# Spline-weight feed-forward on eight cores: tap products two cells ahead, coefficient pieces through two alternating PSUM banks, activation reload in parts

### Which function is being tuned?

```python
# layer 0: x + LN(attention(LN(x))), then x + LN(ffn(LN(x)))
w = spline_reconstruct(control_points, out_size, in_size)   # cubic Catmull-Rom,
# one control point per 128.9 weights, weights [out,in] in row order
gate_w = spline_reconstruct(gate_cp, 8192, 2048)
up_w = spline_reconstruct(up_cp, 8192, 2048)
down_w = spline_reconstruct(down_cp, 2048, 8192)
gate = einsum('bsh,ih->bsi', hidden, gate_w)
up = einsum('bsh,ih->bsi', hidden, up_w)
inter = silu(gate) * up
return einsum('bsi,hi->bsh', inter, down_w)
```

### Which lines change?

In the gate/up stage, (1) `tap_products(i + 2)` is issued after the second scatter of step i, where `tap_products(i + 1)` stood ahead of the first one. (2) A cell's coefficients are made in 12 pieces (256, 256 and 128 columns) where there were 8 of 320; the left and the right result of a piece share one PSUM bank, and the pieces alternate between two banks, so that a piece waits for the masked copy of the piece two before it. (3) The reload of the first group's activations is issued one part for each basis load, in steps 15 to 22, where all 8 parts followed one basis load.

```diff
--- before.py
+++ after.py
@@ -715,14 +715,11 @@
             act_ld = [ring(f"act_ld{g}_", 8) for g in range(2)]
             scat = ring("scat", 4)
 
-            def load_act(y, g):
-
-                for i in range(4):
-                    y.wait_ge(scat[i], 16 * 16 * (g + 1))
-                for i in range(8):
-                    y.dma_start(out=AP(acts[g], i * 8 * 512, [[acts[g].shape[1], 128], [512, 8], [1, 512]]),
-                                in_=AP(act_d[g], i * 1024 * 512, [[512, 128], [128 * 512, 8], [1, 512]])
-                                ).then_inc(act_ld[g][i], 16)
+            def load_act(y, g, i):
+
+                y.dma_start(out=AP(acts[g], i * 8 * 512, [[acts[g].shape[1], 128], [512, 8], [1, 512]]),
+                            in_=AP(act_d[g], i * 1024 * 512, [[512, 128], [128 * 512, 8], [1, 512]])
+                            ).then_inc(act_ld[g][i], 16)
 
             with contextlib.ExitStack() as gc:
                 coef = big
@@ -738,8 +735,7 @@
                 pg = [gc.enter_context(nc.psum_tensor(f"pg{i}", [128, 512], F32)) for i in range(2)]
                 pu = [gc.enter_context(nc.psum_tensor(f"pu{i}", [128, 512], F32)) for i in range(2)]
                 pz = [gc.enter_context(nc.psum_tensor(f"pz{i}", [128, 512], F32)) for i in range(2)]
-                pl = gc.enter_context(nc.psum_tensor("pl", [128, 512], F32))
-                pr = gc.enter_context(nc.psum_tensor("pr", [128, 512], F32))
+                pw = [gc.enter_context(nc.psum_tensor(f"pw{i}", [128, 512], F32)) for i in range(2)]
                 gb_ld, gt_ld = ring("gb_ld", 2), ring("gt_ld", 2)
                 td_ev, z_mm, z_ev, c_mm, l_ev, r_ev, b_mm, s_ev, a_ev = sems(
                     "td_ev", "z_mm", "z_ev", "c_mm", "l_ev", "r_ev", "b_mm", "s_ev", "a_ev")
@@ -747,10 +743,12 @@
                 def tiles(g):
                     return 5 if g < NG - 1 else 4
 
-                def piece(g, k):
-
-                    mt, w, half = k // 4, k // 2 % 2, k % 2
-                    return mt, w, 320 * half
+                NP = 12
+
+                def piece(k):
+
+                    mt, w, third = k // 6, k // 3 % 2, k % 3
+                    return mt, w, 256 * third, 256 if third < 2 else 128
 
                 def home(g, mt, w, c0):
                     return ((g * GMT + mt) * 2 + w) * GROWS + c0
@@ -762,17 +760,20 @@
                             g = i % NG
                             if i >= 2:
                                 y.wait_ge(z_mm, 2 * (i - 1))
-                                y.wait_ge(c_mm, 8 * min(i - 1, NG))
+                                y.wait_ge(c_mm, NP * min(i - 1, NG))
                             y.dma_start(out=gb[i % 2][:, :], in_=g_basis_d[g, :, :]).then_inc(gb_ld[i % 2], 16)
                             if i < NG:
                                 if i >= 2:
                                     y.wait_ge(td_ev, i - 1)
-                                    y.wait_ge(r_ev, 8 * (i - 1))
+                                    y.wait_ge(r_ev, NP * (i - 1))
                                 y.dma_start(out=gtap[i % 2][:, :], in_=g_tap_d[g, :, :]).then_inc(gt_ld[i % 2], 16)
                                 y.dma_start(out=gpow[i % 2][:, :], in_=g_pow_d[g, :, :]).then_inc(gt_ld[i % 2], 16)
                                 y.dma_start(out=gmsk[i % 2][:, :], in_=g_mask_d[g, :, :]).then_inc(gt_ld[i % 2], 16)
                             if i == NG + 2:
-                                load_act(y, 0)
+                                for k in range(4):
+                                    y.wait_ge(scat[k], 16 * 16)
+                            if NG + 2 <= i < NG + 10:
+                                load_act(y, 0, i - NG - 2)
                         for i in range(8):
                             y.wait_ge(act_ld[0][i], 16)
 
@@ -781,7 +782,7 @@
                         def tap_products(g):
                             p.wait_ge(gt_ld[g % 2], 48 * (g // 2 + 1))
                             if g >= 2:
-                                p.wait_ge(c_mm, 8 * (g - 1))
+                                p.wait_ge(c_mm, NP * (g - 1))
                             p.tensor_tensor(gtd[g % 2][:, :].rearrange("p (m r) -> p m r", m=GMT),
                                             gtap[g % 2][:, :].rearrange("p (m r) -> p m r", m=GMT),
                                             AP(gpow[g % 2], 0, [[GROWS, 128], [0, GMT], [1, GROWS]]),
@@ -795,30 +796,30 @@
                                                  in_=at[n % 4][:, :], in_offset=None).then_inc(scat[n % 4], 16)
 
                         tap_products(0)
+                        tap_products(1)
                         n = 0
                         for i in range(2 * NG):
-                            if i + 1 < NG:
-                                tap_products(i + 1)
                             for rt in range(tiles(i % NG)):
                                 scatter(n)
                                 n += 1
+                                if rt == 1 and i + 2 < NG:
+                                    tap_products(i + 2)
 
                     @blk.tensor
                     def _(t):
                         def weights(g, k):
-                            mt, w, c0 = piece(g, k)
-                            n = 8 * g + k
+                            mt, w, c0, nw = piece(k)
+                            n = NP * g + k
                             if k == 0:
                                 t.wait_ge(td_ev, g + 1)
                                 t.wait_ge(gb_ld[g % 2], 16 * (g // 2 + 1))
-                            td = gtd[g % 2][64 * w:64 * w + 64, mt * GROWS + c0:mt * GROWS + c0 + 320]
+                            if n >= 2:
+                                t.wait_ge(r_ev, n - 1)
+                            td = gtd[g % 2][64 * w:64 * w + 64, mt * GROWS + c0:mt * GROWS + c0 + nw]
                             lr = gb[g % 2][64 * w:64 * w + 64, 2048 + mt * 256:2304 + mt * 256]
-                            if n >= 1:
-                                t.wait_ge(l_ev, n)
-                            t.matmul(pl[:, 0:320], lr[:, 0:128], td, start=True, stop=True, tile_position=(64 * w, 0))
-                            if n >= 1:
-                                t.wait_ge(r_ev, n)
-                            t.matmul(pr[:, 0:320], lr[:, 128:256], td, start=True, stop=True,
+                            t.matmul(pw[n % 2][:, 0:nw], lr[:, 0:128], td, start=True, stop=True,
+                                     tile_position=(64 * w, 0))
+                            t.matmul(pw[n % 2][:, 256:256 + nw], lr[:, 128:256], td, start=True, stop=True,
                                      tile_position=(64 * w, 0)).then_inc(c_mm, 1)
 
                         def project(i, q):
@@ -839,7 +840,7 @@
                             g = i % NG
                             if rt == 0:
                                 t.wait_ge(z_ev, 2 * (i + 1))
-                                t.wait_ge(r_ev, 8 * min(i + 1, NG))
+                                t.wait_ge(r_ev, NP * min(i + 1, NG))
                             if n >= 2:
                                 t.wait_ge(a_ev, n - 1)
                             for w, acc in ((0, pg), (1, pu)):
@@ -852,7 +853,7 @@
 
                         for q in range(4):
                             project(0, q)
-                        for k in range(8):
+                        for k in range(NP):
                             weights(0, k)
                         n = 0
                         for i in range(2 * NG):
@@ -860,19 +861,21 @@
                                 combine(i, rt, n)
                                 n += 1
                                 if rt < 4 and i + 1 < NG:
-                                    weights(i + 1, 2 * rt)
+                                    weights(i + 1, 3 * rt)
+                                    weights(i + 1, 3 * rt + 1)
                                 if rt < 4 and i + 1 < 2 * NG:
                                     project(i + 1, rt)
                                 if rt < 4 and i + 1 < NG:
-                                    weights(i + 1, 2 * rt + 1)
+                                    weights(i + 1, 3 * rt + 2)
 
                     @blk.scalar
                     def _(s):
                         def left(g, k):
-                            mt, w, c0 = piece(g, k)
-                            s.wait_ge(c_mm, 8 * g + k + 1)
-                            c0 = home(g, mt, w, c0)
-                            s.copy(coef[:, c0:c0 + 320], pl[:, 0:320]).then_inc(l_ev, 1)
+                            mt, w, c0, nw = piece(k)
+                            n = NP * g + k
+                            s.wait_ge(c_mm, n + 1)
+                            h0 = home(g, mt, w, c0)
+                            s.copy(coef[:, h0:h0 + nw], pw[n % 2][:, 0:nw]).then_inc(l_ev, 1)
 
                         def features(i, mt, done):
                             s.wait_ge(z_mm, 2 * i + mt + 1)
```

(25 more changed lines are left out.)

### What did one profiled run look like?

How to read it: one execution, slowest core, us unless ns; L and a number is a source line. 1 busy time by engine, 2 the same in 40 slices (tenths; PEclk the granted TensorE clock), 3 DMA queues, 4 the chain that set the end, 5 groups by cost and what they waited for, 6 DMA issues and landing times. The chain is left out here.

```text
span 2528.8 us, 25109 instructions; the slowest of 8 cores (2509.9 to 2528.8 us)
## 1 busy us (share of the span) xinstructions
PE 1846.4 (73%) x7680; PEld 701.8 (28%) x7680; DVE 829.3 (33%) x1212; ACT 676.3 (27%) x1156; POOL 301.0 (12%) x305
## 2 busy tenths in 40 slices
PE   2289999999957776777766951366666967899874
PEld 1234444444411111111112420212222322333331
DVE  6712222222223444334341047633332322211205
ACT  3200000000024343333432112233333433444433
POOL 0000000000000000000000000033333442311203
PEclk9999999999967777777777975578888988999997
DMA  4466544454220000000004535433326464323226
GB/s 151 124 70 73 81 78 73 73 86 73 55 76 25 34 17 34 17 34 34 17 17 61 73 111 205 157 109 117 115 99 199 146 189 135 98 79 88 83 96 241
DMA packets 143229, 230.32 MB, mean 91 GB/s; under 512 B 10112, under 2 KB 113152, under 8 KB 135680
## 3 DMA queue, kind: packets, MB, share of 16 engines
q1 hardware_dynamic: 65792, 163.69, 19.6%
q0 software_dynamic: 77312, 65.03, 15.5%
HBM read 211.90 MB, written 50.33 MB: 104 GB/s over the span
## 5 line engine op out<-in xcount | busy, mean ns | idle before, releaser
L408 PE MATMUL pq<-x2T,wq 128*128 128x512 bf16 x2560 | 555.9, 380 | 17.5 <-DMA wq<-wqkvT 17.3
L408 PEld LDWEIGHTS pq<-x2T,wq 128*128 128x128 bf16 x2560 | 250.9, 98 | 322.2 <-issue 22.8
L559 ACT ACTIVATE pT<-psc 128x512 bf16<-128x512 f32 x384 | 229.2, 598 | 318.4 <-PE psc L532 318.3
L532 PE MATMUL psc<-qall,kb 128*128 128x512 bf16 x384 | 174.3, 470 | 71.3 <-DVE attnout L568 51.8
L426 DVE TENSOR_SCALAR kst<-pq,bqkvsb 128x512 bf16<-128x512 f32 x128 | 96.1, 751 | 346.0 <-PE pq L408 346.0
L585 DVE TENSOR_TENSOR pT<-pT,cmasksb 128x512 bf16<-128x512 bf16 x256 | 108.8, 425 | 290.6 <-ACT pT L559 290.3
L1072 PE MATMUL py<-dzs,dcoef 128*128 128x512 bf16 x704 | 185.6, 386 | 1.2 <-DVE xyE L1136 1.2
L499 PE MATMUL pav<-pT,vT 128*128 128x512 bf16 x384 | 169.6, 442 | 0.0
L497 PE MATMUL prow<-pT,onessb 128*1 128x512 bf16 x384 | 164.4, 428 | 5.4 <-DVE pT L585 1.8
L559 ACT ACT_TABLE_LOAD x1 | 1.3, 1283 | 601.5 <-PE psc L532 601.5
L793 POOL DMA_INDIRECT act_d<-gact,idxsb x128 | 124.5, 972 | 252.4 <-DVE gact L923 234.8
(11 more groups left out here) (89 smaller groups left out, 1746.0 us busy)
## 6 DMA issues: line engine op xcount, KB each, us to landing
wq<-wqkvT POOLq DMA_DIRECT2D x24, 1024.0 KB, 13.7
gb<-g_basis SPq DMA_DIRECT2D x26, 640.0 KB, 4.5
xt<-x_row SPq DMA_DIRECT2D x16, 1024.0 KB, 5.0
kvbuf<-kst SPq DMA_DIRECT2D x128, 128.0 KB, 2.2
db<-d_basis SPq DMA_DIRECT2D x32, 480.0 KB, 3.5
gtap<-g_tap SPq DMA_DIRECT2D x13, 640.0 KB, 5.2
kb<-kvbuf SPq DMA_DIRECT2D x16, 512.0 KB, 3.7
vb<-kvbuf SPq DMA_DIRECT2D x16, 512.0 KB, 4.7
```

What stands on the lines that cost most here:

```text
L408: mm = t.matmul(pq[tix][:, :], wq[w % 2][:, hc * 256 + (oc % 2) * 128:hc * 256 + (oc % 2) * 128 + 128], x2T[:, hc * S + tg * 512:hc * S + ...
L532: t.matmul(psc[c % 4][:, :], kb[h % 2][:, c * 128:c * 128 + 128], q_all[:, h * TPC + ts * 512:h * TPC + ts * 512 + 512], start=True, stop= ...
L559: s.activation(pT[ts][:, c * 512:c * 512 + 512], psc[c % 4][:, :], AF.Exp, bias=0.0, scale=SCALE).then_inc(p_exp, 1)
```

### How long did it take before?

| | us |
|---|---|
| time, median of 3 runs | 2531.4 (2529.95 to 2532.47) |
| the profiled execution, its own time | 2530.37 |
| its span, slowest core | 2528.8 |
| spans of the eight cores | 2509.9 to 2528.8 |
| PE busy in the span | 1846.4 (73%) |
| DVE, ACT, POOL busy | 829.3, 676.3, 301.0 |

### Faster or slower?

Change in run time: -4.0%.

The kernel takes 2432.43 us (median of 4 runs, 2426.78 to 2442.60) against 2531.93 us before; the ratio is 0.9603, 95% interval 0.9559 to 0.9648. The forecast was 2446 us. Some executions of these kernels ran slower, at a lower clock on one half of the chip; every time and ratio told here is of the others.

What follows compares the result with a forecast made beforehand. TensorE was taken to set the first pass's pace, standing once per cell for the next tap product. The terms 58 + 12 + 20 - 2 - 3 = 85 us gave 2446 us, 8 times in 10 between 2428 and 2470.

Steps and rivals of the forecast that it cites:

- The wait goes: First pass: TensorE's 12 waits for the next cell's tap product, 58.2 us, lie on the path and nearly all go.
- The clock comes back: First pass: matmuls at the lower clock after each of 12 stops cost 1 us a stop, 12 us in all gained.
- The pieces: First pass: 12 pieces through two alternating banks bring little; nothing counted as gained, 3 us lost at the start.
- the longer start of 12 pieces: Start of the first pass: 12 pieces where there were 8 were to cost 3 us.
- the wait in the tile: First pass: TensorE waits for the masked copy 40 times, 14.1 us; a tile's third piece still waits for the first's copy.
- The reload in parts: Basis load no longer stands behind 8 MB: the longest basis wait, 19.7 us, vanishes, counted as 20 us gained.
- contention: Reload parts and scatters running beside each other, below rates already seen: 2 us lost.
- The other side: First pass: half-microsecond waits in every tile bring the lower clock, over 1 us more per 64 tiles, about 2540 us; slower: 0.03.

### Why was the prediction right on the time, and wrong on three terms of it?

The main cause of the measured outcome is the tap product two cells ahead. Moved alone, it took the kernel from 2530.0 to 2464.1 us (ratio 0.9719, 95% interval 0.9687 to 0.9750), and the first pass, the stretch in which the coefficients are made, from 267.8 to 194.7 us, 73 of the 98 us by which the mean span fell with the whole change (added to the pieces instead, the move took it from 260.5 to 181.9 us, 79 us). The pieces added 13 us, and the reload in parts 14.

- **The wait goes: right.** The prediction put the 12 waits for the tap product, 58.2 us, on the path, because the product itself takes 2.89 us and only its place behind the last scatter of the cell made it late. With the product alone moved, no such wait is left in the cells.
- **The clock comes back: right in kind, half the size.** The prediction counted 1 us of slower matmuls behind each of the 12 stops, 12 us. With the move alone TensorE's busy time between the first pass's first `combine` and its last piece fell by 23 us in the mean of the cores, 1.9 us a stop. Core 1 shows it for almost the same number of matmuls, before and then with the product alone moved (PE, PEld, DVE, ACT, POOL busy, clock, DMA share, GB/s):

```profile
1648.50:1902.80 254.30, 178.14 (x620) 52.86 (x620) 83.93 (x154) 86.88 (x178) 88.49 (x69) 0.83 0.31 111
1650.90:1831.80 180.90, 155.11 (x619) 50.20 (x619) 82.90 (x154) 85.80 (x178) 88.59 (x69) 0.99 0.44 156
```

  About 7 us of it were lost again to new idle time, nearly all of it ahead of the `pr` piece, which waits for the masked copy (on core 1 that wait grew from 13.3 to 19.3 us). The prediction didn't count that, and the two errors partly cancel: 70 us were forecast for the waits and the clock, and 73 measured.
- **The pieces: this step failed.** The forecast said that 12 smaller pieces through two alternating banks gain nothing, and lose 3 us with the longer start of 12 pieces ahead of the first `combine`. Added to the moved product they took the first pass from 194.7 to 181.9 us, a gain of 12.8 us: a term mis-sized by 16 us and of the wrong sign, more than the 13.6 us between the forecast and the time. Without the moved product they gained 7.3 us, from 267.8 to 260.5, so part of their worth comes only once TensorE sets the pace without stops. In the start, 12 pieces took 9.4 us where 8 took 13.2, since a piece now overlaps the copies of the one before it. In the cells the gain is 9.0 us, about 0.75 us each. Two rows of core 0 with only the product moved show part of it: TensorE waits for the masked copy ahead of a tile's last `pr` piece, and again ahead of the next cell's first `combine`.

```profile
1744.11 0.29 PE L822 MATMUL pr<-gtd,gb 64*128 64x320 bf16 x1 [0.37 <-DVE coefact L916]
...
1749.18 0.59 PE L849 MATMUL pg<-gzs,coefact 128*128 128x512 bf16 x2 [0.39 <-DVE coefact L916]
```

  With the pieces a tile takes 3.33 us where it took 3.42, about 4 us in the pass, and the wait at the cell's start, 5.7 us in 12 cells, falls to 0.9 us. The prediction looked at the wait in the tile alone. It was right there: the third piece of a tile still waits for the first one's copy, and the row with this wait has grown (14.1 us before, 30.2 us after) though the tile is shorter. TensorE has its other work of the tile behind it sooner and waits longer for the same copy, so the total of waits was no measure of the gain. One such wait after the change:

```profile
1744.50 0.21 PE L820 MATMUL pw<-gtd,gb 64*128 64x128 bf16 x1 [0.58 <-DVE coefact L920]
```

  Smaller pieces without the alternating banks would have been a loss: that kernel took 2561.7 us. How much of the 9.0 us in the cells the shorter last piece gives, and how much the banks, no run separates.
- **The reload in parts: right in kind, 4 us too large.** The forecast was 20 us for the wait on the basis load behind the burst, less 2 for contention. With the burst put back the second pass (from the last piece to the last `combine`) took 142.4 us, with the parts 128.4, so 14.0 us. The basis wait was worth 23.1 us in the mean of the cores (the 19.7 us of the forecast were the shortest of the eight before), and the contention 9, not 2: the parts slow single scatters, VectorE waits for one of four activation tiles, and TensorE behind it, 14.9 us against 6.1 with the burst. With six activation tiles and the same parts beside the basis loads (253 GB/s on core 0, against 242) the second pass fell to 115.5 us, which shows that it was the buffers' depth and not the mean bandwidth.
- **The other side.** The prediction gave 3% to a slower kernel, and named small waits in every tile at a lower granted clock as the way to it, 2540 us. It didn't happen in this kernel, which ran the first pass at 0.97 with 30 us of waits of at most about 1 us. It did happen with the same 12 pieces through one pair of banks, at a clock of 0.70 and 2561.7 us: the 3% were given to something real, one detail of the change away.

The sum by the trace is 73 + 13 + 14 = 100 us, where 85 were forecast. The mean span fell by 98.4 us and the median time by 99.5, so nothing of weight is left unexplained. The forecast's main term, the waits, was right by its mechanism; that the rest came out within the range is in part luck, since the reload was put 4 us too high and the pieces 16 us too low.

### What carries over to other kernels?

When an engine waits once per loop step for a short operation on an in-order queue, look at what stands ahead of it in that queue. Moving it one step earlier returned the wait and the slow matmuls behind it, and here cost no memory, since the second buffer was there already. A wait that grows after a change isn't a loss by itself; measure the period from one tile to the next. When a burst of DMA is spread out, the next thing to look at is the depth of the buffers that are released by other, small DMAs in the same stretch.

### What did the runs show of the hardware?

TensorE's clock fell to the lower of its two levels without any long stop. With 12 pieces through one pair of banks its waits on the copies in the first pass were at most 0.8 us each, 72 us in 308 us on core 0, and the granted clock was 0.70 on average, with tiles wholly at 1.2 GHz. With the whole change, 30 us of such waits in 184 us, it was 0.97. The Trainium skill, "TensorE: Matmul & The Clock Gate", section "A second HAM failure mode: psum-queue depth-cycling", tells of a kernel in which frequent short idle stretches between groups of matmuls made the clock swing between its two levels; the trace of the one-pair kernel agrees: the clock was 0.50 from 1740 to 1752 us, four `project` matmuls took 1.02 us again at 1754.8 us, and the mean over the pass was 0.70.

A scatter of one 128x512 tile landed in 2.5 us (median) beside basis loads alone, and in 7.7 us while the burst of 8 parts was in flight (core 0 of the kernel before, 1975 to 2045 us and 1920 to 1955 us). Beside the single parts of 1 MB, with the traffic of core 0 at 242 GB/s on average, VectorE waited up to 5.7 us for a tile to come free, and TensorE up to 3.8 us behind it.
